# The eighth x tile of a scan block one turn earlier, transposed sums in the last block, and expert weights on ScalarE

### Which function is being tuned?

```python
# selective scan
x, z = jnp.split(hidden_states @ in_proj_w, 2, axis=-1)
xc = silu(causal_conv4(x) + conv_b)
ssm_p = jnp.einsum('bdl,ed->ble', xc, x_proj_w)
dt_r, Bm, Cm = (rmsnorm(part) * w for part, w in split(ssm_p, (R, N, N)))
dt = softplus(jnp.einsum('blr,dr->bdl', dt_r, dt_proj_w) + dt_bias)
def step(h, inp):
    h = jnp.exp(dt_t[..., None] * A) * h + dt_t[..., None] * B_t[:, None, :] * x_t[..., None]
    return h, jnp.einsum('bdn,bn->bd', h, C_t)
y = (ys + D_param * xc) * silu(z)
out = jnp.einsum('bdl,hd->blh', y, out_proj_w)
# experts, behind x = x + layernorm(out)
weights, selected = jax.lax.top_k(x @ gate_w.T, 2)
weights = softmax(weights)
w_full = sum(one_hot(selected, E) * weights[..., None])
result = x @ base_w.T + base_b + 2.0 * jnp.einsum('ebsr,eor,bse->bso', low, lora_B, w_full)
```

### What does the change do?

The eighth x tile of the next block is projected, convolved and passed through SiLU from turn 6 on, in a PSUM bank and a buffer of its own (`PZ`, `xc_more`), and the RMS norm, the step sizes and u follow earlier in turn 7. The projection of z starts two states later. The turns are written out, where the middle ones stood in a loop. In the last block the state sums, the skip and z are made with tokens on partitions; their rows come back as they are and are transposed on TensorE for tiles 12 to 15. ScalarE makes the softmax of the two expert weights and casts the indices. The first of two rows of expert shares lies in PSUM.

```diff
-Z_LATE = 9
+Z_LATE = 11
+        def y_rows(t):
+            i = t - LAST * TB
+            return (hs, dbx)[i // 2][:, i % 2 * 2:i % 2 * 2 + 2, :].rearrange("p a n -> p (a n)")
+        def xc_of(k, m):
+            return xc_more[:] if m == MT - 1 and k % 2 else xc[:, m, :]
+        def first_share(t):
+            return ps[:, 7 if t < WITH_SCAN - 1 else 3, 448:448 + NE]
-        def turns(eng, k, turn):
...
+        def turns(k, turn):
+            for m in range(MT):
                 turn(k, m, m % 2)
...
# SyncE
+                    if kb == LAST:
+                        sp.dma_start(y_turned[:, :, mb * P:(mb + 1) * P].rearrange("t p c -> p t c"),
+                                     yo[:, 1 - par, :].rearrange("p (t c) -> p t c", c=P)).then_inc(y_store[1 - par], 16)
...
+                    if t // TB == LAST:
+                        sp.dma_start(y_rows(t), y_turned[t % TB]).then_inc(done, 16)
...
# TensorE
-                        elif kind(k, m)[4]:
-                            px_read(T + MT + 1)
...
+                    if k == LAST:
+                        for t in range(TB):
+                            mm = pe.matmul(ps[:, PX, t * P:t * P + P], xnT[:, c, k * BLK + t * P:k * BLK + t * P + P], wzr[:, par, c, :],
+                                           start=(c == 0 and t == 0), stop=(c == KC - 1 and t == TB - 1), skip_group_check=True)
...
+                def turn_y(t, half):
...
+                    for c in range(TB):
+                        mm = pe.transpose(ps[:, PU, c * P:c * P + P], y_rows(t)[:, (half * TB + c) * P:(half * TB + c + 1) * P],
+                                          keep.ident[:])
...
+                        if k == LAST:
+                            for c in range(TB):
+                                mm = pe.matmul(ps[:, PY, c * P:c * P + P], hc[:, n % HC_RING, c * P:c * P + P], keep.ident[:],
+                                               start=False, stop=(n == NS - 1 and c == TB - 1), is_transpose=True,
+                                               skip_group_check=True)
+                            mm.then_inc(s.ys, 1)
...
-                        if px and 2 * n < KC:
+                        if px and not last and 2 * n < KC:
...
+                        if px and m == MT - 2 and 6 <= n < 6 + KC // 2:
+                            for c in range(2 * n - 12, 2 * n - 10):
+                                project_x(k, MT - 1, 1, c, PZ)
-                        c = n - (KC - 1 if last and px else Z_LATE)
+                        c = n - Z_LATE
...
-                        if last and px and n == 9:
-                            count_x(k, m, par)
-                        if last and px and n == 10:
+                        if last and px and n == 1:
+                            count_x(k, MT - 2, 0)
+                            count_x(k, MT - 1, 1)
+                        if last and px and n == 4:
+                            pe.wait_ge(s.zs, T)
                             mean_square(k)
-                        if last and px and n == 12:
+                        if last and px and n == 8:
                             step_sizes(T + 1, 0, True, px)
...
# ScalarE
-                def second_weight(t):
...
+                def expert_weights(t):
+                    j = t % 2
+                    less, apart, both = gap[:, j:j + 1], second[:, j:j + 1], total[:, j:j + 1]
...
+                    act.activation(less, top8[:, j, 0:1], ACT.Copy, scale=-1.0).then_inc(o.sum, 1)
+                    act.activation(idf[:, j, :], idx[:, j, 0:2], ACT.Copy).then_inc(o.idx, 1)
...
+                    act.activation(apart, top8[:, j, 1:2], ACT.Identity, bias=less).then_inc(o.sum, 1)
...
+                    act.activation(both, apart, ACT.Exp).then_inc(o.sum, 1)
...
+                    act.activation(both, both, ACT.Ln, bias=1.0).then_inc(o.sum, 1)
...
+                    act.activation(wt[:, j, 0:1], both, ACT.Exp, scale=-1.0).then_inc(o.wt, 1)
+                    act.activation(wt[:, j, 1:2], both, ACT.Exp, scale=-1.0, bias=apart).then_inc(o.wt, 1)
...
+                        if px and m == MT - 2 and n == 12:
+                            take_x(k, MT - 1, 1, PZ)
+                            select_x(k, MT - 1, 1)
...
-                        if last and px and n == 10:
-                            silus(k, m, par)
...
# GpSimd
-                            if not last and n == 11:
-                                take_u(T + 1, m + 1, 1 - par)
+                            if n == (12 if last else 11) and T + 1 < NB * MT:
+                                take_u(T + 1, (m + 1) % MT, 1 - par)
...
-                    if last and px:
-                        take_u(T + 1, 0, 0)
...
# VectorE
-                    dve.tensor_tensor(gap[:, j:j + 1], top8[:, j, 1:2], top8[:, j, 0:1], ALU.subtract).then_inc(o.pick, 1)
...
-                    dve.tensor_copy(idf[:, j, :], idx[:, j, 0:2]).then_inc(o.idx, 1)
...
-                    dve.tensor_scalar(total[:, j:j + 1], second[:, j:j + 1], 1.0, None, ALU.add).then_inc(o.sum, 1)
...
-                    dve.reciprocal(wt[:, j, 0:1], total[:, j:j + 1]).then_inc(o.sum, 1)
...
-                    dve.tensor_tensor(wt[:, j, 1:2], second[:, j:j + 1], wt[:, j, 0:1], ALU.mult).then_inc(o.sum, 1)
...
-                        dve.tensor_scalar(mix[:, j, i, :], eid[:], idf[:, j, i:i + 1], wt[:, j, i:i + 1],
-                                          ALU.is_equal, ALU.mult).then_inc(o.sum, 1)
+                        dve.tensor_scalar(mix[:, j, :] if i else first_share(t), eid[:], idf[:, j, i:i + 1], wt[:, j, i:i + 1],
+                                          ALU.is_equal, ALU.mult).then_inc(o.one, 1)
...
+                        if px and m == MT - 2 and n >= NS - TAPS:
+                            tap(k, MT - 1, 1, n - (NS - TAPS))
...
-                        if last and px and n == 11:
+                        if last and px and n == 8:
                             rms(k, RK, NX, bcT, s.bc_out, 16 * (k + 1), s.bc_sb)
+                            rms(k, 0, RK, dtT, s.dtm, (k + 1) * MT, s.dt_in)
                         if last and px and n == 12:
-                            rms(k, 0, RK, dtT, s.dtm, (k + 1) * MT, s.dt_in)
-                        if last and px and n == 14:
                             steps(T + 1, 0)
```

More of the change, by code:

```diff
@@ L1029, in scan_weights, with scan_stage @@
                (w.dp[:], t["d_skip"]))
-def scan_stage(nc, ctx, ps, keep, work, xnT, room, weights_in, w_in, bc, x2_out, y_out, w_tail, w_gate_low, base_b, w_up, expert_ids, out):
+def scan_stage(nc, ctx, ps, keep, work, xnT, room, weights_in, w_in, bc, x2_out, y_out, y_turned, w_tail, w_gate_low, base_b, w_up, expert_ids, out):
     r = semaphores(nc, ctx, "r", "a neg dt_ones")
@@ L1046, in scan_stage @@
     o = semaphores(nc, ctx, "t", "w w3 w2 bb y0 y1 x0 x1 x2 o st1 ag1 ln1 rs1 nm1 cen1 up x3 st2 ag2 ln2 rs2 nm2 cen2 xn tr ev gl top "
-                   "idx pick wt sum mix scl ltr lev base bs st3 ag3 ln3 rs3 nm3 cen3 up3 fin out0 out1 out2 out3")
+                   "idx wt sum mix one scl ltr lev base bs yt yev st3 ag3 ln3 rs3 nm3 cen3 up3 fin out0 out1 out2 out3")
     y_tail = [ctx.enter_context(nc.semaphore(f"t_y{t}")) for t in range(WITH_SCAN, NT)]
@@ L1341, in _ @@
                 for k in range(NB):
-                    turns(sp, k, turn)
+                    turns(k, turn)
                 sp.wait_ge(s.dbx, NB * MT * (NS - NPD))
@@ L1370, in project_x @@
                         pe.wait_ge(wx[par], weights(k, m, par))
-                        if k >= 0:
+                        if k >= 0 and bank == PX:
                             pe.wait_ge(s.dts, T + 1)
@@ L1374, in project_x @@
                                 pe.wait_ge(s.zs, T)
+                        elif k >= 0:
+                            px_read(T + MT - 1)
                         else:
@@ L1407, in count_x @@
                     first, last = kind(k, m)[3:]
-                    pe.matmul(ps[:, PXP, :], xw_one[:, par, :], tile(xc, m), start=first, stop=last).then_inc(s.xp, 1)
+                    pe.matmul(ps[:, PXP, :], xw_one[:, par, :], xc_of(k + 1, m), start=first, stop=last).then_inc(s.xp, 1)
                 def mean_square(k):
@@ L1442, in out_proj @@
                             pe.wait_ge((o.y0, o.y1)[t % 2], 16 * (t // 2 + 1))
-                        else:
+                        elif t < LAST * TB:
                             pe.wait_ge(y_tail[t - WITH_SCAN], 16)
+                    if t >= LAST * TB and m % TB == 0:
+                        pe.wait_ge(o.yev, 2 * (t - LAST * TB) + m // TB + 1)
                     mm = pe.matmul(ps[:, out_bank(t), :], y_buf(t)[:, m, :], w_rows(m), start=(m == 0), stop=(m == MT - 1))
@@ L1447, in out_proj @@
                         mm.then_inc(o.o, 1)
+                def turn_y(t, half):
+                    if half == 0:
+                        pe.wait_ge(y_tail[t - WITH_SCAN], 16)
+                    pe.wait_ge(o.yev, 2 * (t - LAST * TB) + half)
```

(99 more changed lines are left out.)

49 lines of the change are left out of this document (27 added, 22 removed).

### What did one profiled run look like?

The page is one execution under the profiler, slowest core; times in us unless marked ns, Lnnn a source line. Parts: engine busy times, 40 slices in busy tenths (PEclk is TensorE's granted clock), DMA queues, the critical chain, the costliest instruction groups (busy, mean ns, idle before and its releaser), DMA issues. The chain is left out here.

```text
span 2188.8 us, 28318 instructions
## 1 busy us (share of the span) xinstructions
PE 1906.6 (87%) x7500; PEld 821.8 (38%) x7500; DVE 1681.4 (77%) x2483; ACT 1239.0 (57%) x2576; POOL 989.5 (45%) x775
## 2 busy tenths in 40 slices
PE   5899999999999879866888888887888888888895
PEld 2344444344444235432333333332333333333442
DVE  6678578567776337596999999998999889899532
ACT  2266565555665722156676656655776655666453
POOL 1000000000000011123999889997999887777321
PEclk9799999999999989987999989999999999999998
DMA  7244253351542232024100140005000341110400
GB/s 185 54 86 85 49 93 65 68 87 40 83 79 62 74 121 70 10 89 196 30 27 22 45 163 29 28 21 218 29 30 25 110 152 34 49 39 29 130 25 20
DMA packets 105520, 155.78 MB, mean 71 GB/s; under 512 B 15182, under 2 KB 69198, under 8 KB 101151
## 3 DMA queue, kind: packets, MB, share of 16 engines
q1 hardware_dynamic: 105375, 154.08, 26.8%
HBM read 119.47 MB, written 34.08 MB: 70 GB/s over the span
## 5 line engine op out<-in xcount | busy, mean ns | idle before, releaser
L1919 POOL TENSOR_TENSOR hc<-hs,work 128x512 f32<-128x512 f32 x512 | 672.9, 1332 | 143.0 <-DVE hs L2115 132.6
L1518 PE MATMUL ps<-hc,identity 128*128 128x512 f32 x1024 | 523.7, 624 | 26.2 <-POOL hc L1919 23.6
L1791 ACT ACTIVATE ps<-dts,na 128x512 f32<-128x512 f32 x512 | 345.6, 683 | 173.6 <-DVE hs L2115 172.5
L531 ACT ACTIVATE probs<-ps 128x512 f32<-128x512 f32 (+1 forms) x608 | 316.6, 577 | 223.4 <-PE ps L421 135.0
L2115 DVE TENSOR_TENSOR_SCAN hs<-ps,state,dbx 128x512 f32<-128x512 f32 x256 | 318.4, 1270 | 18.1 <-ACT ps L1791 15.9
L2115 DVE TENSOR_TENSOR_SCAN hs<-ps,dbx 128x512 f32<-128x512 f32 x256 | 304.4, 1210 | 20.2 <-ACT state L1754 9.3
L721 POOL TENSOR_TENSOR t_sin<-q_swap,cos_sin 128x512 f32<-128x512 f32 x32 | 41.6, 1301 | 601.3 <-DVE q_swap L608 601.3
L1518 PEld LDWEIGHTS ps<-hc,identity 128*128 128x128 f32 x1024 | 191.3, 197 | 320.5 <-issue 171.5
L645 DVE TENSOR_REDUCE mx<-ps 128x1 f32<-128x512 f32 (+3 forms) x432 | 271.4, 666 | 35.4 <-PE ps L385 19.4
L2089 DVE TENSOR_TENSOR dbx<-ps,work 128x1024 f32<-128x1024 f32 x192 | 230.9, 1203 | 12.0 <-ACT ps L1683 12.0
L385 PE MATMUL ps<-k,q 96*128 96x512 bf16 (+3 forms) x768 | 228.3, 337 | 9.2 <-DVE mx L645 5.5
(11 more groups left out here) (215 smaller groups left out, 2487.7 us busy)
## 6 DMA issues: line engine op xcount, KB each, us to landing
work<-bc_d SPq DMA_DIRECT2D x32, 1024.0 KB, 13.4
weights<-in_w_in SPq DMA_DIRECT2D x64, 256.0 KB, 2.7
split_parts<-parts SPq DMA_DIRECT2D x32, 384.0 KB, 5.3
k<-split_parts SPq DMA_DIRECT2D x96, 128.0 KB, 4.5
q<-split_parts SPq DMA_DIRECT2D x96, 128.0 KB, 4.4
y_d<-yo SPq DMA_DIRECT2D x32, 256.0 KB, 2.1
weights<-in_w_qkv SPq DMA_DIRECT2D x8, 768.0 KB, 4.5
probs<-in_L_attn_x SPq DMA_DIRECT2D x4, 1024.0 KB, 12.2
```

What stands on the lines that cost most here:

```text
L531: act.activation(probs[:, j % 2, h:h + heads, hi - w:hi], st_ps[u % SLOTS][:, 0:heads * w].rearrange("p (x n) -> p x n", x=heads), ACT.Exp ...
L1518: pe.matmul(ps[:, PY, :], keep.ident[:], hc[:, n % HC_RING, :], start=False, stop=(n == NS - 1)).then_inc(s.ys, 1)
L1791: act.activation(ps[:, PDA + DA_SLOT[n], :], dts[:, par, :], ACT.Exp, scale=col(na, m, n)).then_inc(s.da, 1)
L1919: pool.tensor_tensor(hc[:, n % HC_RING, :], hs[:, n % RING, :], bcb[:, NS + n, :], ALU.mult).then_inc(s.hc, 1)
```

### How long did it take before?

| | |
|---|---|
| median of 3 runs | 2187.0 us (2183.96 to 2189.75) |
| profiled execution: its own time, its span | 2190.68 us, 2188.8 us |
| busy: PE, DVE, ACT, POOL | 87%, 77%, 57%, 45% |
| granted TensorE clock, mean | 0.951 |
| the scan's four blocks start near | 1020, 1263, 1505 and 1750 us |
| the eight token tiles behind the scan start near | 2048 us |

### What happened to the run time?

Faster: a run takes 0.65% less time than it did.

The kernel became faster by less than forecast: 2173.87 us (median of 5 runs, 2172.66 to 2177.33) against 2187.0 us. The ratio is 0.9935, with a 95% interval of 0.9922 to 0.9948. The forecast was 2147 us.

A forecast was written before the change was run, and what follows sets the result against it. Bound taken: VectorE around the change, VectorE and TensorE together in the last block. Minus 15, minus 30 and plus 5 us sum to minus 40 us, from 2187.0 us to 2147 us, between 2124 and 2172 us.

The forecast's parts named there:

- The eighth x tile a turn sooner: At three changes of block: VectorE's waits for a decay and copied u go, 5 us each, minus 15 us.
- The last block: Transposed sums save TensorE time, VectorE loses 2.5 us; turns 4 us shorter, over eight turns minus 30 us.
- four small operations: Last block, VectorE: the cast and three operations behind it take 1.63 us, counted within 2.5 us saved a turn.
- The eight transposes back per tile: Behind the scan, TensorE limits: four tiles get eight transposes back each, 4 times 1.2 us, plus 5 us.
- ScalarE's additional operations: Behind the scan: ScalarE's seven small operations fall into idle time, with no cost counted.
- the later z: Last block only: z in pieces of 128 costs TensorE about 0.6 us more; its later start got no term.
- The way to slower that the forecast named: Last block: adding transposes cost 1.09 us per state, TensorE gains 3.2 us a turn, about 2203 us; slower chance 0.04.

### Why the forecast of 2147 us was too low, term by term

The change makes the kernel faster by 13 us in the median (2173.87 against 2187.0 us), and its profiled span by 17 us: in the trace about 44 us were won (14.3 us at the changes of block, 29.3 us in the last block) and 27 us lost. The main cause of the gain is the last block, whose first seven turns fall from 256.8 to 227.5 us. Two thirds of that is the small operations that left VectorE: with the expert weights put back there alone, these turns took 19.2 us more and the kernel 2194.2 us, no faster than the kernel before beside it (2190.34 us). The main cause of the shortfall is that z, made two states later in ordinary turns and eight in the last of a block, holds back two things. With the next block's B and C rows sent ahead of the transfer that waits for z, the kernel took 2160.16 us, and with z early again in the ordinary turns as well, 2145.2 us, 45.1 us less than the kernel before beside them: with the two repaired, the forecast gain of 40 us is there (some 6 us of the 45.1 us are for a reason that was not tried).

**The eighth x tile a turn sooner, minus 15 us: right.** The forecast took VectorE's waits at the three changes of block, 5 us each, and added no work. Turns 6 and 7 together fell by 4.3 us and 5.3 us at the first two. VectorE's idle time in them fell from 8.3 and 7.7 us to 3.5 and 2.2 us, and its work grew by 0.5 us at most. At the third change they rose by 9 us; with the B and C rows sent ahead they fell by 4.7 us. That is 14.3 us.

**The last block, minus 30 us: right in its sum.** The forecast had TensorE save 4.6 us a turn by transposing and VectorE 2.5 us by what it loses, and the turn 4 us, over eight turns. Seven turns lost 29.3 us, the eighth about 1 us more (40.2 to 39.1 us up to the first product of tile 8). The transposes gave TensorE more than the forecast 4.6 us a turn: 33.9 us of work became 27.2 us on average over five turns (169.3 and 135.8 us divided by five). But TensorE set little of the turn: with the sums as before, and so 5.5 us more of its work in a late turn, the seven turns took only 11.7 us more in all. VectorE's work fell by 3.2 us a turn over the same five (174.0 and 158.1 us divided by five), where 2.5 us were forecast. VectorE, busy for 31.56 us of a turn of 32.50 us, is the limit.

The forecast read 1.63 us from the rows of four small operations without asking why one of them took 0.93 us and another 0.14 us. The difference is GpSimd. In the last block of the kernel before, the 20 small operations of VectorE that took 0.89 to 1.13 us all read two SBUF tensors, or went from SBUF to SBUF over several columns, and all ended 0.01 to 0.03 us behind a GpSimd instruction. With the weights on VectorE, but written so that all but one row of shares avoid these two forms, the kernel took 2179.8 us instead of 2194.2 us. The Trainium skill, in "SBUF — State Buffer", section "Who interferes with whom", says that a VectorE instruction with two SBUF inputs contends with a GpSimd instruction that reads SBUF, that one in a two-port mode contends with GpSimd too, and that whichever issues first has the shared port pair for its whole instruction while the other is blocked. The trace agrees: such a product of 128x1 elements ended at 1959.23 us, GpSimd's instruction at 1959.22 us. "VectorE: DVE Perf Modes" of the Trainium skill, section "Mode 2×_2P — use both read ports for one tensor", describes such a mode as one in which each read port streams one half of the same tensor. No run here shows the mode of an instruction; the cast of two columns took up to 0.97 us beside GpSimd, and two casts of one column 0.19 us together.

**The eight transposes back per tile, plus 5 us: right.** From the first product of tile 8 to the end it takes 145.3 us, before 140.6 us: 4.7 us. With the sums, and so the transposes behind the scan, taken back alone it takes 141.2 us: the transposes are 4.1 us of it. With the weights back on VectorE, and so without ScalarE's additional operations, it takes 145.4 us: moving these to ScalarE cost nothing there, as forecast.

**The step that failed: the later z had no term, and cost about 28 us.** The forecast said of moving the x tile and what goes with it that nothing is added in sum, and priced z only by what its products cost TensorE in the last block. That z is made later, by two states in ordinary turns and by eight in the last turn of a block, it put at nothing without a reason. Two waits came of it. First, SyncE's program has the loads of the base weights, which wait for the last z of the third block, ahead of the broadcast of the last block's B and C rows. In the kernel before that z was made at state 3, and the rows were the later of the two. After, z is made from state 11 on, the loads waited 30.4 us for it and held the rows back behind them, and VectorE stood 13.59 us for the rows. With the two exchanged, the kernel took 2160.16 us, 30.2 us less than the kernel before beside it, where the change as it was gave 13.1 us. Second, ScalarE takes z at state 2 of the next turn, ahead of its decays. With z two states later it waited 14.3 us in all over three blocks, and VectorE for the decays. With z from state 9 in these turns again, 15 us came off, and VectorE's waits for decays over these blocks fell from 29.5 us to 14.7 us.

**The way to slower that the forecast named** (transposes that add into PSUM at the price of 136-column products) did not occur: four of them took 0.60 us.

The sum by the trace, up to the first scan, in turns 0 to 5 and 6 to 7 of the first three blocks, in the first seven turns of the last and behind them: plus 0.9, plus 8.3, minus 0.6, minus 29.3 and plus 3.6 us give, but for rounding, the 17.0 us by which the span fell. The forecast's terms were minus 15, minus 30 and plus 5 us. Add the 13.6 us of VectorE's wait for the rows and the 8.3 us by which the ordinary turns grew (some 15 us for the later z, less 6 us won there for a reason that was not tried), and minus 18 us is left.

### What carries over to other kernels?

When an operation moves later, list everything that waits for its semaphore, on every engine and on the queue that issues transfers: a transfer that waits holds back all that stands behind it in program order, related or not (here VectorE stood 13.59 us for it). When a one-column operation takes five times as long as its neighbour, look at what ended at the same instant before counting operations: here, writing these operations so that they read one column each was worth 11.8 of the 19.2 us that taking them off the engine was worth. And weigh an engine's saved work by the turn it sets: 5.5 us of TensorE's work in a turn were worth at most 2.5 us of its length.

### What was not expected of the hardware?

A VectorE product of one element per partition took 0.93 us beside a busy GpSimd and 0.16 us beside an idle one, and its end fell within 0.03 us of the end of GpSimd's instruction, as did the ends of all 20 small operations that took 0.89 us or more in the last block. The form of the operation decides: the second weight as a product of two tensors took 0.93 us, with a scalar operand 0.21 us. With the operations in this form on VectorE, one of the two rows of shares still waits (0.74 us for 128x8 elements from SBUF to SBUF, its end 0.03 us behind the end of a GpSimd instruction), while the row that goes to PSUM took 0.29 us.
